# Rolling the turns and the experts of an attention-and-MoE kernel into hardware loops

### What is the reference?

```python
x = x + _L0_attn_ref(_layernorm(x), w_qkva, gamma)
# attn: qkva = rmsnorm(x) @ w_qkva.T ; q, kv, a ; y = scan(a_j * y + kv_j) along the sequence ; q * y
x = x + _L0_ffn_ref(_layernorm(x), router_w, w0, w1, wo)
# ffn: top-2 gating with capacity C = 256 per group and expert
#   expert_inputs  = einsum('GSEC,GSM->EGCM', dispatch, x)
#   hidden         = gelu(expert_inputs @ w0) * (expert_inputs @ w1)
#   expert_outputs = einsum('EGCH,EHM->EGCM', hidden, wo)
#   out            = einsum('EGCM,GSEC->GSM', expert_outputs, combine)
```

### What does the change do?

The loops over turns and over experts were written out by Python; now most of each is a hardware loop. In the pipeline, turns 2 to G - 3 become a loop of two passes of two turns each, and the turns ahead and behind stay written out. Experts 0 to 6 become a loop of seven passes, and the last expert stays written out. On SyncE the routing stage's loop over m does the same. Inside a loop, the values of turn and expert are registers, and so are the counts waited for and the ring's addresses that are worked out from them. stand_apart and wait_apart, which were there before, act in some places only where a Turn is not fixed: for those, an added semaphore increment on SyncE is new.

```diff
--- before.py
+++ after.py
@@ -308,8 +308,13 @@
 
 
 
-            for i in range(-2, G + 2):
+            for i in range(-2, 2):
                 stage_fn(Turn(i))
+            with eng.Fori(2, G - 2, 2) as i:
+                stage_fn(Turn(i, 2))
+                stage_fn(Turn(i + 1, 3))
+            for i in range(G - 2, G + 2):
+                stage_fn(Turn(i))
 
         def live(i, ahead):
 
@@ -317,8 +322,9 @@
 
 
         def experts(eng, fn):
-            for e in range(E):
-                fn(Turn(e), e == E - 1)
+            with eng.Fori(0, E - 1) as e:
+                fn(Turn(e, 0), False)
+            fn(Turn(E - 1), True)
 
         def weight_loads(sync, e, hc):
 
@@ -443,12 +449,12 @@
             step(Turn(1))
             first_weights(2 * STAGES, HC)
 
-            for m in range(1, FT - 1):
-                step(Turn(m * 2))
-                slots_are_empty(Turn(m))
-                empty_slots(Turn(m + 1), batches[0:2])
-                step(Turn(m * 2 + 1))
-                empty_slots(Turn(m + 1), batches[2:4])
+            with sync.Fori(1, FT - 1) as m:
+                step(Turn(m * 2, 2))
+                slots_are_empty(Turn(m, 1))
+                empty_slots(Turn(m + 1, 2), batches[0:2])
+                step(Turn(m * 2 + 1, 3))
+                empty_slots(Turn(m + 1, 2), batches[2:4])
             slots_are_empty(Turn(FT - 1))
             for i in range(G - 2, G + 1):
                 step(Turn(i))
```

### Where does the old version spend its time?

One profiled execution on the slowest core, in us unless ns is written; L12 is line 12 of the kernel. 1 busy time (PEld: TensorE's weight loads), 2 busy tenths in 40 slices (PEclk: granted clock), 3 DMA queues, 4 the chain that ended last, 5 costly groups with the idle time before them and its releaser, 6 DMA issues.

```text
span 1793.5 us, 25584 instructions
## 1 busy us (share of the span) xinstructions
PE 1702.1 (95%) x10284; PEld 1517.6 (85%) x10284; DVE 832.0 (46%) x1672; ACT 709.6 (40%) x1236; POOL 389.8 (22%) x309
## 2 busy tenths in 40 slices
PE   5999894899999999999999999999999999999995
PEld 4777774799999998889899999988888999999894
DVE  5887864333453345334533453345333533353331
ACT  4655442233343334334433343334333533353331
POOL 3366656411111111111111111111111111111111
PEclk9988986899999999999999999999999999999998
DMA  9346523111321132113211321133113311332222
GB/s 310 133 167 224 168 98 128 60 24 24 86 57 24 24 86 57 24 24 86 57 24 25 83 60 25 24 77 66 24 24 69 74 24 24 68 75 61 76 64 59
DMA packets 113038, 129.67 MB, mean 72 GB/s; under 512 B 14552, under 2 KB 100504, under 8 KB 112792
## 3 DMA queue, kind: packets, MB, share of 16 engines
q1 hardware_dynamic: 88344, 94.21, 17.5%
q0 software_dynamic: 24576, 33.83, 11.2%
HBM read 68.23 MB, written 68.16 MB: 76 GB/s over the span
## 4 chain that ended last, share of the span: by engine, by line
PE 83%; DVE 5%; POOL 4%; issue 4%; ACT 2%; DMA 2%; SPq 0%; ACTq 0%; POOLq 0%; DVEq 0%
PE bank L1190 51%; PE bank L1206 27%; POOL slots L553 3%; PE bank L1054 2%; PE bank L1130 2%; DVE y L815 1%; DVE st L836 1%; POOL sums L604 1%; DMA xring<-slots 1%; ACT xn L627 1%; DMA slots<-rows,sloti 0%; ACT rows L643 0%; POOL pw L536 0%; DVE z L821 0%; PE bank L1100 0%
## 5 line engine op out<-in xcount | busy, mean ns | idle before, releaser
L1015 DVE TENSOR_TENSOR y<-bank,sig 128x512 f32<-128x512 f32 (+1 forms) x352 | 243.0, 690 | 561.7 <-PE bank L1190 545.4
L604 POOL DMA_INDIRECT sums<-xring x128 | 202.7, 1583 | 1233.9 <-ACT xring L756 1123.8
L1190 PE MATMUL bank<-xThi,whi 128*128 128x512 f32 x1408 | 427.3, 384 | 2.7 <-issue 2.7
L742 ACT ACTIVATE hhi<-y 128x512 fp32r<-128x512 f32 (+1 forms) x352 | 222.2, 631 | 519.4 <-DVE y L1015 516.2
L1190 PE MATMUL bank<-xTlo,whi 128*128 128x512 f32 x1408 | 426.6, 383 | 0.0
L1190 PE MATMUL bank<-xThi,wlo 128*128 128x512 f32 x1408 | 424.5, 382 | 1.4 <-issue 1.4
L1206 PE MATMUL bank<-whi,hhi 128*128 128x256 f32 (+1 forms) x1408 | 390.3, 277 | 0.3 <-issue 0.3
L1206 PE MATMUL bank<-wlo,hhi 128*128 128x256 f32 (+1 forms) x1408 | 388.4, 276 | 0.0
L1206 PE MATMUL bank<-whi,hlo 128*128 128x256 f32 (+1 forms) x1408 | 388.0, 276 | 0.0
L1018 DVE TENSOR_TENSOR hlo<-y,hhi 128x512 fp32r<-128x512 f32 (+1 forms) x352 | 244.8, 695 | 245.4 <-ACT hhi L742 244.7
L736 ACT ACTIVATE sig<-bank 128x512 f32<-128x512 f32 (+1 forms) x352 | 209.4, 595 | 277.4 <-PE bank L1190 275.1
(11 more groups left out here) (109 smaller groups left out, 1072.9 us busy)
## 6 DMA issues: line engine op xcount, KB each, us to landing
stage<-in_L_ffn_w_kernel SPq DMA_DIRECT2D x160, 128.0 KB, 3.0
slots<-fill SPq DMA_DIRECT2D x32, 520.0 KB
xring<-slots SPq DMA_DIRECT2D x32, 520.0 KB
stage<-in_L_ffn_wo_kernel SPq DMA_DIRECT2D x80, 128.0 KB, 3.2
xring<-in_L_attn_x SPq DMA_DIRECT2D x16, 512.0 KB
sums<-xring SPq DMA_DIRECT2D x16, 512.0 KB
slots<-rows,sloti POOLq DMA_INDIRECT x128
sums<-xring POOLq DMA_INDIRECT x128, 3.8
```

Source lines behind the costliest of these rows:

```text
L604: pool.indirect_dma_start(sums[:, :], bass.IndirectOffsetOnAxis(idx, 0), ysb[:, t % 2, j, :], None, compute_op=ALU.add).then_inc(added, 16)
L742: act.activation(hhi[0:n, hc % 3, :], hf[0:n, hc % 2, :], ACT.Copy).then_inc(h_hi, 1)
L1015: dve.tensor_tensor(hf[0:n, hc % 2, :], up[hc % 2][1][0:n, :], gel[0:n, hc % 2, :], ALU.mult).then_inc(mul_done, 1)
L1190: last = pe.matmul(lines(up[hc % 2][w][:, :]), (whi, wlo)[wp][:, hc, at:at + P], lines((xThi, xTlo)[xp][:, t % 2, k, :]), start=m == 0 and ...
```

### How fast was the old version?

| what | value |
|---|---|
| time, median of 3 runs | 1797.34 us (1795.67 to 1797.93) |
| the profiled execution's own time | 1795.27 us |
| its span | 1793.5 us |
| instructions in the span | 25584 |
| TensorE busy | 1702.1 us (95%) |
| VectorE, ScalarE, GpSimd busy | 832.0, 709.6, 389.8 us |
| mean granted TensorE clock | 0.969 of full speed |

### What was predicted before the run?

TensorE was taken to bound the expert stage, a chain across engines the routing stage before it. Expert jumps 9 us, routing turns 10 us and the routing jump 3 us sum to 22 us: 1797 + 22 = 1819 us, range 1801 to 1850 us.

### Did it help?

The edit cost 1.9% of the run time.

The changed kernel takes 1827.94 us (median of 10 runs, 1815.41 to 1837.48) against 1793.24 us (1788.68 to 1797.93) for the kernel before in the same measurements: ratio 1.0194, 95% interval 1.0167 to 1.0221, slower by some 35 us. Its profiled execution has a span of 1827.5 us, 34 us over that of before.

What follows compares the result with a forecast made beforehand.

Steps and rivals of the forecast that it cites:

- TensorE bounds the expert stage: Expert stage: TensorE never idles from about 400 to 1690 us, so the stage costs what TensorE costs.
- A jump costs 2.5 to 4 us on every engine: Jumps back, six expert passes and one in routing: 2.5 to 4 us each, estimated from issue gaps of 2.6 to 4.9 us.
- TensorE can hide 1.8 us: End of an expert pass: TensorE hides 1.8 us of a late sequencer; 1 to 2 us stay uncovered, 6 x 1.5 = 9 us.
- ScalarE is no freer than TensorE at the end of a pass: End of an expert pass: ScalarE's copy to xring ends at 690.09 us, its next gelu was to start at 689.97 us.
- Register arithmetic hides in the expert stage: Expert stage: register arithmetic costs nothing, since ScalarE waits 1.5 us before a hhi anyway.
- The routing stage loses 13 us: Routing stage: 2.5 us on each of four looped turns through VectorE's dependent chains, 10 us, plus 3 us for the middle jump.
- The other side: Routing-stage issue gaps come from fetching straight-line code, met once when looped; jumps hide within 1.8 us: 1788 us; faster 0.07.

### Why the direction was right and the size of the expert stage was not

The forecast was 1819 us, in the range 1801 to 1850 us, slower by 22 us. The measured time is 1827.94 us against 1793.24 us, slower by 34.7 us, a factor of 1.0194 (1.0167 to 1.0221).

The main cause, shown: **TensorE's jump back over a pass of some 2250 recorded instructions waits 3.3 to 3.8 us for the head of the pass to be fetched again, six times.** With what follows from it, this is 19 to 23 of the 35 us: 21.1 and 18.8 us by the medians of the two kernels told next, 22.7 us in the trace. With TensorE's experts alone written out and every other loop kept, the ratio fell from 1.0194 to 1.0082, and a pass from 184.7 to 180.9 us. With the pass cut into two half passes, which adds jumps, no jump took over 0.221 us, instruction fetches fell from 93 packets to 22, a pass took 180.88 us, and the ratio was 1.0094. So it is not the jump that costs but the body that is too long to stay; where between some 1130 and 2250 recorded instructions the limit lies, no run shows. The Trainium skill, page "Runtime: NRT & Kernel Launch", section "Instruction fetch mechanics", says that TensorE's instruction memory holds 2048 instructions and is refilled in 16 KiB blocks of 256, and that a taken branch whose target isn't in the current window of two pages stalls for a fetch. The traces agree on the packets of 16 KB and on the stall over some 2250 recorded instructions. They differ on the window: a jump back over some 1130 instructions, more than four such blocks, took at most 0.221 us, and the measurement decides.

Point by point:

- *TensorE bounds the expert stage, so what it idles is lost.* Right. Of the 34 us between the two profiled executions 24.0 us lie between the first and the last matmul of that stage.
- *A jump costs 2.5 to 4 us on every engine.* The size was right for TensorE (3.34 to 3.84 us), wrong for the others: in the expert stage ScalarE's branches took at most 0.045 us and VectorE's at most 0.067 us. The forecast took the price from idle gaps called issue in the routing stage of the kernel before. That kernel's turns are written out, so those gaps were no jumps, and that the price fits TensorE is luck.
- *TensorE can hide 1.8 us, which leaves 1 to 2 us a pass, 9 us in all.* This is the term that was mis-sized: the expert stage lost 24 us. At the end of expert 1 the branch began 1.6 us before the queued matmuls ran out (702.22 against 703.83 us, where the next matmul would have followed), and branch and register work together took 3.7 us; over the six jumps they took 3.7 to 4.2 us and 2.1 to 2.6 us stayed open, 13.9 us in all. The forecast had no term for what comes behind the gap: the first three chunks then took 9.97 us in the one pass where the clock stayed at 2.4 GHz, 10.8 to 11.1 us in the five others, where the granted clock was 0.50 for 3.4 us, against 9.35 us before. Six restarts cost 8.8 us. The first pass was 2.6 us longer besides, and the last 1.2 us shorter: 13.9 + 8.8 + 2.6 - 1.2 = 24.1 us. The 2.6 us need not be the jump's: the first pass was 2.1 and 3.4 us longer in two kernels where TensorE doesn't stop.
- *ScalarE is no freer than TensorE at the end of a pass.* Wrong in effect. Its jump cost nothing, and even a table load of 1.28 us at each pass, which the loop added and the forecast had overlooked, left the pass at 180.9 us once TensorE no longer jumped.
- *Register arithmetic hides in the expert stage.* Right: with all counts in registers and TensorE's pass cut in two, a pass took 180.88 us, against 180.86 us before.
- *The routing stage loses 13 us: 10 us by register work in VectorE's chains, 3 us by a jump.* The size was near: 9.6 us in the profiled execution, and 34.7 us in all against 23.2 us for a kernel without the routing loops makes 11.5 us. The kernels in which TensorE doesn't stop between experts but all routing loops stay took 13.6 and 15.9 us more than before. The reasons were not right. VectorE's idle gaps of up to 0.6 us, where register work would show, add up to 11.7 us over the four looped turns against 8.6 us before, 3 us and not 10; its jump of 4.2 us lay within a wait that was as long without it; and with VectorE's turns written out the ratio was 1.0171 (1.0143 to 1.0200), not clear of 1.0194. The traces show the loss spread over the engines: the four looped turns take 146.5 us on ScalarE against 133.1 us before, and 144.2, 142.0 and 141.6 us with TensorE's, VectorE's or ScalarE's turns alone written out. They also show that TensorE signals 1.5 to 3 us late in three looped turns, whichever of these three engines is written out. What brings the late signal about stays open: the loops of SyncE and GpSimd, and any two loops together, were not tried.
- *The other side: two idle gaps of 4.6 and 4.9 us in the routing stage come from fetching fresh straight-line code, the loop meets them once, and the time falls to 1788 us.* It didn't happen, and it couldn't: the gaps, at 248 and 277 us, lie behind the looped turns, which end before 236 us on every compute engine of the kernel before. In the expert stage straight-line code was fetched ahead while TensorE worked: before the change TensorE's queue fetched 16 KB about every 21 us, and TensorE has no idle time between experts in any pass.

The price depends on where the code lies. With only the expert loops kept, the kernel took 1834.17 us (ratio 1.0220), more than with the whole change, since TensorE stopped a second time, for 1.9 us, two matmuls behind each jump, until 1.6 us after one more 16 KB fetch had landed. With the same code moved by 64 instructions that stop was gone, a pass took 184.9 instead of 187.5 us, and the kernel 1816.95 us (ratio 1.0115).

### What carries over to other kernels?

Before rolling a loop on the engine that bounds the kernel, count the instructions of its body there: TensorE's 2250 cost about 3.8 us at each jump, half as many cost nothing, and an inner loop over half the body is the cheap repair. Price a gap on TensorE by the gap and by the slow matmuls behind it. When a small unrelated edit moves a looped kernel by about 1%, look at the first instructions behind the jump before looking for a cause in the edit.

### What did the runs show that was not expected?

- A jump can wait for two fetches in a row. Seven recorded instructions ran between them; 64 instructions of padding at the start of the program saved 17 us. Why the padding helps is inferred; no record tells where a fetched block ends.
- An idle stretch of about 2 us on TensorE was followed by the granted clock of 0.50 in five of six cases, and not in the one with the longest stretch, 2.4 us. With ScalarE's turns written out it was four of six. After the double stop the clock stayed there for 6.8 us at five of six jumps.
- The changed kernel varies more from run to run than the one before: 1815 to 1837 us against 1789 to 1798 us. The number of jumps with the half clock behind them and the start of the expert stage both vary between traces; that they explain the spread isn't shown.
- VectorE's jump in the routing stage, over some 320 recorded instructions, is recorded as a branch of 0.063 us but let nothing follow for 4.2 us, with an 8 KB instruction fetch in between (145.35 to 145.72 us); in the expert stage, over 237 instructions, VectorE went on within 0.3 us. A branch's own duration doesn't tell what it cost there: look for the next record.
- Recorded starts of TensorE's matmuls in the routing stage can be 3 to 6 us ahead of the semaphores that they set, in the kernel before too. The releaser that the waits name is then wrong, here "remote".
